# A quantised product with W_ff under a gated low-rank product: the work on the weights is spread differently over the engines, and two row tiles multiply during it

## The diff under test

The weight tile's second step, `wback`, goes from VectorE to GpSimd, and ScalarE evicts the whole transposed tile instead of one half. There is a third `wq` buffer, `wT` is laid out by groups of four weight tiles, and W tiles are loaded through four staging buffers of which the last tiles use two. As soon as a group g of 512 output columns is there, row tiles r = 0 and 1 are multiplied with it (`unit(r, g)`, evicted by `yunit`); the loop over rows begins at row 2. The matrices behind `W_b_rank` are multiplied into `W_c_model` (`wcm16`), no longer into `W_b_rank`, which is loaded as float16 (`wbr16`). GpSimd issues the W loads after those small matrices have come, and the loads of rows wait for W tiles. ScalarE's `xnorm` reads the row itself, with a scale and a bias that GpSimd computes (`power`); `v16` has one buffer, `xT` four and `y16` three. Cut to its core; lines of before that are left out stand above:

```diff
+R = 2
 NU = 6
-NX = 3
+NX = 4
+NY = 3
...
+SLOT = [0, 1, 2, 3] * 3 + [0, 1, 0, 1]
...
+UNIT = {(0, 0): 0, (1, 0): 1, (0, 1): 2, (1, 1): 3, (0, 2): 4, (1, 2): 5, (0, 3): 6, (1, 3): 7}
+LAST = [max(UNIT[r, g] for g in range(4)) + 1 for r in range(R)]
...
-        wT = sb("wT", [128, NT, D], F16)
+        wT = sb("wT", [128, 4, NT, 512], F16)
+        ub = [sb(f"ub{i}", [128, D]) for i in range(5)] + [uB5]
+        y16 = sb("y16", [128, NY, D], F16)
...
-        v16 = sb("v16", [128, 2, D], F16)
+        v16 = sb("v16", [128, D], F16)
+        wq = [wq0, wq1, sb("wq2", [128, D], F16)]
         xT = sb("xT", [128, NX, NT, 128], F16)
...
+        wbr16 = sb("wbr16", [128, NT, 64], F16)
...
-        wsm = sb("wsm", [64, 64])
-        wbrS = sb("wbrS", [128, NT, 64])
-        wbrT = sb("wbrT", [64, 4, 128])
+        wsmT = sb("wsmT", [64, 128])
...
+            sync.wait_ge(w_ld[1], 16)
             uload(0)
+            sync.wait_ge(w_ld[3], 16)
             uload(1)
             transpose(0)
+            sync.wait_ge(w_ld[0], 32)
+            uload(2)
             transpose(1)
-            uload(2)
             uload(3)
...
+            transpose(2)
+            sync.wait_ge(a_pre, 6)
+            uload(4)
+            sync.wait_ge(p_wt, NT)
+            uload(5)
+            for c in range(R + 1, C):
+                transpose(c)
+                if c + 3 < C:
+                    uload(c + 3)
...
-            scalar.dma_start(out=wbrS[:], in_=wbr_h.rearrange("(t p) n -> p t n", p=128)
-                             ).then_inc(wbr_ld, 16)
+            scalar.dma_start(out=ub[4][0:64, :], in_=wcm_h).then_inc(wcm_ld, 16)
...
             def quant(oc):
                 scalar.wait_ge(d_ws, 3 * oc + 3)
-                if oc >= 2:
-                    scalar.wait_ge(p_wt, oc - 1)
-                scalar.activation(out=wq[:, oc % 2, :], in_=stg[oc % NS][:], func=ACT.Identity,
+                if oc >= 3:
+                    scalar.wait_ge(p_wt, oc - 2)
+                scalar.activation(out=wq[oc % 3][:], in_=stg[SLOT[oc]][:], func=ACT.Identity,
                                   scale=wstat[:, oc, 2:3], bias=cst[:, 0:1]).then_inc(a_wq, 1)
             def wevict(oc):
                 scalar.wait_ge(p_wt, oc + 1)
-                scalar.activation(out=wT[:, 8:16, oc * 128:(oc + 1) * 128],
-                                  in_=tps[:, oc % 2, 8:16, :],
+                k = oc % 4
+                scalar.activation(out=wT[:, oc // 4, :, k * 128:(k + 1) * 128],
+                                  in_=tps[:, oc % 2, :, :],
                                   func=ACT.Identity).then_inc(a_we, 1)
...
             def xnorm(c):
-                scalar.wait_ge(d_v, c + 1)
+                scalar.wait_ge(g_nb, 2 * c + 2)
                 if c >= 2:
                     scalar.wait_ge(d_s, c - 1)
-                scalar.activation(out=xn[:, c % 2, :], in_=v16[:, c % 2, :], func=ACT.Identity,
-                                  scale=st(c, XS)).then_inc(a_xn, 1)
+                scalar.activation(out=xn[:, c % 2, :], in_=ub[c % NU][:], func=ACT.Identity,
+                                  scale=st(c, RS), bias=st(c, NB)).then_inc(a_xn, 1)
...
+            scalar.wait_ge(d_cst, 7)
             evict(4, wbsT[:], ffnps[:, 0:128].rearrange("p (a b) -> p a b", a=2))
...
+            evict(5, wsmT[:], ffnps[0:64, 512:640])
+            quant(0)
+            moments(0)
+            quant(1)
+            wevict(0)
+            quant(2)
+            evict(6, wcm16[:], ffnps[:])
+            wevict(1)
+            quant(3)
+            moments(1)
+            wevict(2)
+            quant(4)
+            wevict(3)
+            quant(5)
+            z2evict(0)
+            moments(2)
+            wevict(4)
+            quant(6)
+            wevict(5)
+            z2evict(1)
+            quant(7)
+            wevict(6)
+            quant(8)
+            wevict(7)
+            quant(9)
+            wevict(8)
+            quant(10)
+            wevict(9)
+            quant(11)
+            z2evict(2)
+            wevict(10)
+            quant(12)
+            moments(3)
+            wevict(11)
+            quant(13)
+            wevict(12)
+            quant(14)
+            wevict(13)
+            quant(15)
+            wevict(14)
+            wevict(15)
+            scalar.wait_ge(a_wq, NT)
             xnorm(0)
-            for c in range(C):
+            zevict(0)
+            silu(0)
+            xnorm(1)
+            zevict(1)
+            xnorm(2)
+            for c in range(R, C):
                 zevict(c)
-                if c >= 1:
-                    silu(c - 1)
+                silu(c - 1)
...
-                    vector.wait_ge(x_tr[(c - 2) % NX], ring(c - 2, NX))
-                    vector.wait_ge(a_xn, c - 1)
+                if c >= 1:
+                    vector.wait_ge(x_tr[(c - 1) % NX], ring(c - 1, NX))
                 vector.wait_ge(d_sm, 4 * c + 4)
-                vector.tensor_scalar(out=v16[:, c % 2, :], in0=ub[c % NU][:], scalar1=st(c, NM),
+                vector.tensor_scalar(out=v16[:], in0=ub[c % NU][:], scalar1=st(c, NM),
...
+            def yevict(c, done, bank, col, n):
+                vector.wait_ge(p_ffn, done)
+                vector.scalar_tensor_tensor(out=yslice(c, col, n),
+                                            in0=ffnps[:, bank * 512:bank * 512 + n],
+                                            scalar=st(c, XS), in1=brep[:, col:col + n],
+                                            op0=ALU.mult, op1=ALU.add).then_inc(d_y, 1)
+            def yunit(r, g):
+                yevict(r, UNIT[r, g] + 1, UNIT[r, g] % 3, g * 512, 512)
...
+            wscale(0)
+            wscale(1)
+            wscale(2)
+            rowmax(0)
+            wscale(3)
+            scaled(0)
+            wscale(4)
+            rowmax(1)
+            wscale(5)
+            rnd(0)
+            scaled(1)
+            wscale(6)
+            wscale(7)
+            yunit(0, 0)
+            rnd(1)
+            rowmax(2)
+            wscale(8)
+            yunit(1, 0)
+            scaled(2)
+            wscale(9)
+            wscale(10)
+            yunit(0, 1)
+            wscale(11)
+            yunit(1, 1)
+            rnd(2)
+            wscale(12)
+            wscale(13)
+            wscale(14)
+            yunit(0, 2)
+            wscale(15)
+            yunit(1, 2)
+            rowmax(3)
+            scaled(3)
+            yunit(0, 3)
+            ssum(0)
+            yunit(1, 3)
+            ssum(1)
+            gate(0)
+            for c in range(R, C):
+                if c > R:
                     yhalf(c - 1, 1)
                 ssum(c)
-                if c >= 1:
-                    gate(c - 1)
+                gate(c - 1)
...
+            for h in range(2):
+                col = 512 + 64 * h
+                tensor.matmul(ffnps[0:64, col:col + 64], wcrS[:, 0, :], wbsT[:, 0, :],
+                              start=True, stop=False)
+                mm = tensor.matmul(ffnps[0:64, col:col + 64], wcrS[:, 1, :], wbsT[:, 1, :],
+                                   start=False, stop=True)
+                if h == 1:
+                    mm.then_inc(p_pre, 1)
             def wtile(oc):
-                tensor.wait_ge(d_wd, oc + 1)
+                tensor.wait_ge(g_wd, oc + 1)
...
+            def unit(r, g):
+                k = UNIT[r, g]
+                tensor.wait_ge(d_rnd, r + 1)
+                tensor.wait_ge(a_we, 4 * g + 4)
+                if k >= 3:
+                    tensor.wait_ge(d_y, k - 2)
+                for t in range(NT):
+                    mm = tensor.matmul(ffnps[:, (k % 3) * 512:(k % 3 + 1) * 512], xT[:, r, t, :],
+                                       wT[:, g, t, :], start=(t == 0), stop=(t == NT - 1))
+                    if t == NT - 1:
+                        mm.then_inc(p_ffn, 1)
...
+            tensor.wait_ge(a_pre, 5)
+            tensor.wait_ge(wcm_ld, 16)
+            for og in range(4):
+                mm = tensor.matmul(ffnps[:, og * 512:(og + 1) * 512], wsmT[:],
+                                   ub[4][0:64, og * 512:(og + 1) * 512], start=True, stop=True)
+                if og == 3:
+                    mm.then_inc(p_pre, 1)
+            wtile(0)
+            wtile(1)
+            wtile(2)
+            wtile(3)
+            z2(0, 0)
+            wtile(4)
+            unit(0, 0)
+            z2(1, 0)
+            wtile(5)
+            unit(1, 0)
+            wtile(6)
+            wtile(7)
             wtile(8)
...
+            unit(0, 1)
+            wtile(9)
+            unit(1, 1)
+            z2(2, 0)
+            wtile(10)
+            wtile(11)
+            wtile(12)
+            unit(0, 2)
+            wtile(13)
+            unit(1, 2)
+            wtile(14)
+            wtile(15)
+            unit(0, 3)
+            tensor.wait_ge(a_wq, NT)
+            z3(0, 2)
+            unit(1, 3)
+            z3(1, 2)
+            for c in range(R, C):
+                z3(c, c)
...
```

(286 more changed lines are left out.)

## The program it belongs to

```python
xn = layernorm(x)                                  # x: 8 x 4096 x 2048
state = butterfly(xn @ W_b_rank @ W_b_state, A)    # ranks 64, then 256 states
s = state @ W_c_rank @ W_c_model + D_vec * xn
w_scale = max(abs(weight), axis=1) / 127           # weight: 2048 x 2048
w_q = round(weight / w_scale)
x_scale = max(abs(xn), axis=2) / 127
x_q = round(xn / x_scale)
g = silu((x_q @ w_q.T) * x_scale * w_scale + bias)
out = x + s * g
```

## Baseline

| | |
|---|---|
| median of 3 runs | 622.8 us (621.92 to 623.04) |
| the profiled execution | 623.77 us |
| its span, slowest core | 622.2 us (cores 619.2 to 622.2) |
| TensorE matmul busy | 539.9 us, 87% |
| VectorE, ScalarE, GpSimd busy | 489.3, 376.7 and 63.1 us |

### Its profile

One profiled execution on the slowest core, in us unless ns is written; L12 is line 12 of the kernel. 1 busy time (PEld: TensorE's weight loads), 2 busy tenths in 40 slices (PEclk: granted clock), 3 DMA queues, 4 the chain that ended last, 5 costly groups with the idle time before them and its releaser, 6 DMA issues.

```text
span 622.2 us, 8623 instructions; the slowest of 8 cores (619.2 to 622.2 us)
## 1 busy us (share of the span) xinstructions
PE 539.9 (87%) x3008; PEld 263.6 (42%) x3008; DVE 489.3 (79%) x534; ACT 376.7 (61%) x334; POOL 63.1 (10%) x89
## 2 busy tenths in 40 slices
PE   0327384599999999999999999999999999999990
PEld 0126353444444444444444444444444444444440
DVE  0677887678888888888888888888888888888653
ACT  0277667766666666666666666666666666666321
POOL 3011110001111111111111111111111111101000
PEclk9985567699999999999999999999999999999996
DMA  8838596146556565556556565555555555533411
GB/s 233 249 135 166 190 282 241 68 89 172 174 173 172 170 170 170 169 170 170 170 169 171 170 183 173 175 176 173 177 174 173 177 172 176 170 101 103 102 67 69
DMA packets 80764, 102.41 MB, mean 165 GB/s; under 512 B 70290, under 2 KB 70354, under 8 KB 70482
## 3 DMA queue, kind: packets, MB, share of 16 engines
q1 hardware_dynamic: 71168, 50.34, 32.7%
q0 software_dynamic: 7136, 50.87, 22.6%
q10 hardware_dynamic: 2418, 0.66, 0.5%
HBM read 52.05 MB, written 33.55 MB: 138 GB/s over the span
## 4 chain that ended last, share of the span: by engine, by line
PE 83%; DVE 8%; DMA 3%; issue 3%; ACT 2%; DVEq 0%; ACTq 0%; POOLq 0%
PE ffnps L506 72%; PE zps L495 4%; DVE wstat L318 4%; PE zps L484 3%; DMA wcrS<-Wcr 3%; PE tps L472 2%; DVE stats L340 1%; DVE wq L329 1%; DVE wT L335 1%; PE ffnps L527 1%; DVE ub L397 0%; ACT zs L235 0%; ACT wq L195 0%; ACT wT L200 0%; DVE wbsB L309 0%
## 5 line engine op out<-in xcount | busy, mean ns | idle before, releaser
L506 PE MATMUL ffnps<-wT,xT 128*128 128x512 f16 x2048 | 456.4, 381 | 0.0
L506 PEld LDWEIGHTS ffnps<-wT,xT 128*128 128x128 f16 x2048 | 199.1, 98 | 239.6 <-issue 5.1
L235 ACT ACTIVATE zs<-zps,stats 128x1024 f16<-128x1024 f32 x64 | 67.8, 1111 | 165.8 <-PE zps L495 165.8
L376 DVE SCALAR_TENSOR_TENSOR y<-ffnps,stats,brep 128x1024 f16<-128x1024 f32 x64 | 82.0, 1281 | 21.3 <-PE ffnps L506 21.2
L340 DVE TENSOR_REDUCE stats<-q 128x1 f32<-128x2048 f32 x32 | 72.9, 2277 | 8.9 <-ACT q L213 8.9
L397 DVE TENSOR_TENSOR ub<-zs,ub 128x2048 f32<-128x2048 f16 x32 | 73.4, 2293 | 3.7 <-DVE zs L394 0.5
L241 ACT ACTIVATE y<-y 128x2048 f16<-128x2048 f16 x32 | 61.1, 1908 | 11.7 <-DVE y L376 11.7
L213 ACT ACTIVATE q<-ub,stats 128x2048 f32<-128x2048 f32 x32 | 64.2, 2005 | 3.0
L220 ACT ACTIVATE xn<-v,stats 128x2048 f16<-128x2048 f16 x32 | 63.6, 1987 | 0.0
L210 ACT ACTIVATE q<-ub 128x2048 f32<-128x2048 f32 x32 | 61.1, 1909 | 0.1
L472 PE MATMUL tps<-ident,wq 128*128 128x128 f16 x256 | 28.1, 298 | 36.9 <-DVE wq L329 36.7
(11 more groups left out here) (64 smaller groups left out, 204.2 us busy)
## 6 DMA issues: line engine op xcount, KB each, us to landing
ub<-u SPq DMA_DIRECT2D x32, 1024.0 KB, 7.1
out<-ub POOLq DMA_DIRECT2D x32, 1024.0 KB, 4.2
stg<-Wff POOLq DMA_DIRECT2D x16, 1024.0 KB, 10.5
wbrS<-Wbr ACTq DMA_DIRECT2D x1, 512.0 KB, 26.8
wcm<-Wcm POOLq DMA_DIRECT2D x2, 256.0 KB, 17.9
xT<-v SPq DMA_TRANSPOSE x32, 4.5
wbsA<-Wbs ACTq DMA_DIRECT2D x1, 64.0 KB, 11.8
wcrS<-Wcr ACTq DMA_DIRECT2D x1, 64.0 KB, 18.1
```

The source lines that it names most:

```text
L235: scalar.activation(out=zs[:, c % 2, h * 1024:(h + 1) * 1024], in_=zps[:, h * 1024:(h + 1) * 1024], func=ACT.Identity, scale=st(c, XS)).th ...
L376: vector.scalar_tensor_tensor(out=y16[:, c % 2, h * 1024:(h + 1) * 1024], in0=ffnps[:, h * 1024:(h + 1) * 1024], scalar=st(c, XS), in1=bre ...
L506: mm = tensor.matmul(ffnps[:, og * 512:(og + 1) * 512], xT[:, c % NX, t, :], wT[:, t, og * 512:(og + 1) * 512], start=(t == 0), stop=(t == ...
```

## Timing with the edit

New time over old: 1.0951, so slower.

The changed kernel takes 681.88 us (median of 4 runs, 681.08 to 683.07) against 622.92 us beside it: 1.0951 times as long, 95% interval 1.0929 to 1.0972. The profiled execution took 682.27 us, its slowest core 680.4.

A forecast was written before the change was run, and what follows sets the result against it. The prediction took TensorE to bound the kernel from the first undisturbed row tile. One row saved and row 2 beginning near 134 where row 1 began at 132.45 gave 622.8 - 15.35 + 1.6 = 609 us, range 601 to 619.

The forecast's parts named there:

- The loop over rows is left alone: Loop over row tiles: the change does not touch it; TensorE bounds it and a row costs 15.35 us.
- One row less is left after the weights: After the weight stage: three quarters of rows 0 and 1 are done between weight tiles, saving one row, 15.35 us.
- The weight stage goes at the pace of ScalarE: Weight stage: ScalarE evicts (about 2.04 us) and quantises (2.09) each tile, 66 us for 16 tiles, 84 with moments and small evictions.
- GpSimd's scaling back takes 2.3 to 4.6 us: Weight stage, per tile: estimated without a row, from the pace of VectorE's maximum, 2.3 us, to twice that.
- The strongest way to slower: Weight stage: GpSimd's scaling back takes 6 us or more, weights end near 140, time about 630 us; slower had chance 0.12.
- The last eviction ends at 121 us, and row 2 begins 13 us behind it: End of weight stage: two units, z3, two evictions and a silu follow, so row 2 begins near 134, against row 1's 132.45.
- all waiting in the weight stage: Weight stage: ScalarE would end at 116 us if it never waited; with waits and delayed transposes, the last eviction at 121.
- near 32: Weight stage: the assumed start, in us, of ScalarE's work of quantising and evicting.

## Review

### Why the prediction was wrong

Forecast were 609 us, a gain of 14; measured were 681.88 us, a loss of 59.

The main cause of the loss is the price of one operation: scaling the quantised weights back takes 7.15 us for 128x2048 on GpSimd (median 7.16 in the changed kernel) where VectorE took 0.753. Moved alone into the kernel before, it raised the time from 623.52 to 677.42 us; with it put back on VectorE and all else kept, the changed kernel took 620.15. So the move alone costs 53.9 us and the rest of the change alone gains 3.4; that makes a loss of 50.5, and some 8.5 of the 59 us come only where both meet. In the changed kernel sixteen of these operations are 116.7 us of the 164.3 between the first one's start (20.74 us) and the last one's end (185.0); in the rest GpSimd waited 17.0 us for ScalarE's quantising and 14.4 us for row statistics, and issued loads and small operations.

Step by step:

- The loop over rows is left alone: right. A row costs 15.35 us before and after.
- One row less is left after the weights, 15.35 us: right as a term, though the first row of the loop now costs 17.0 us. It follows two units (products of rows 0 and 1 with 512 columns of weights) and a wait of 3.40 us, and its first half takes 8.36 us against 7.07 for that of a later row. From 160 to 200 us, where TensorE was busy for 14.75 of the 40 us, the granted clock averaged 0.62, a mixture of its two levels; from 220 us on it is full. In the kernel before, the slower half belonged to row 0 (9.08 us).
- The weight stage goes at the pace of ScalarE, which evicts and quantises at 2.04 + 2.09 us a tile: the sizes nearly held (1.87 and 2.09), the role did not. ScalarE's evictions stood idle for 59.4 us until transposes had ended, and the transposes 92.0 us until GpSimd had.
- GpSimd's scaling back takes 2.3 to 4.6 us: this step failed. No trace showed it, the guess was taken from VectorE's maximum over as many numbers (2.28 us), and it is 7.15. The length goes with the columns: 3.70 us for 1024, so 3.4 ns for each further one, which leaves some 0.25 us fixed (an estimate from these two lengths). The strongest way to slower had been named rightly, 6 us or more on GpSimd, but sized at 630 us, at 12 us for two tiles; in fact the operations stood in a row on one engine, with waits and small work between them, at over 10 us for each tile.
- The last eviction ends at 121 us, and row 2 begins 13 us behind it: this failed also, without GpSimd. With the scaling back on VectorE the last eviction ended at 129.3 and row 2 began 14.7 us behind it. With GpSimd scaling only half the columns (3.70 us, inside the forecast's range; the right half of the weights was left out) it ended at 143.5, and the kernel took 636.1 us. So the sum was too low even where its own price held: it gave all waiting in the weight stage 5 us. With the scaling back on VectorE ScalarE began to quantise at 18.4 us, not near 32, and still ended later, since it waited 31.4 us: 16.5 for rows to be loaded, 10.2 for transposes and 4.7 for the scales of the weights. The longest wait, 14.4 us, was for the first row, whose load begins only when the second W tile has come and which ScalarE, in its order, needs ahead of the second quantising. Which of these waits sets the end was not tried alone and stays open.

That the loads of W stood behind the scaling back in GpSimd's order was a weaker cause: with ScalarE issuing twelve of them the kernel took 675.53 us, 6.4 less than the changed kernel.

A second price of the move lies on VectorE. Its timeline in the changed kernel:

```profile
69.23 6.74 DVE L419 TENSOR_SCALAR xT<-xT 128x2048 f16<-128x2048 f16 x1 [3.11 <-PE ffnps L563]
...
76.32 8.13 DVE L412 TENSOR_SCALAR v<-ub,stats 128x2048 f16<-128x2048 f32 x1
84.38 2.27 DVE L380 TENSOR_REDUCE wstat<-stg 128x1 f32<-128x2048 f32 x1
```

and GpSimd's over the same time:

```profile
68.24 7.18 POOL L685 TENSOR_SCALAR wq<-wq,wstat 128x2048 f16<-128x2048 f16 x1
...
76.21 7.16 POOL L685 TENSOR_SCALAR wq<-wq,wstat 128x2048 f16<-128x2048 f16 x1
```

The rounding of a row, 0.69 us elsewhere, lasts until just behind the end of GpSimd's operation (75.42), and so does its scaling, 1.35 us elsewhere (GpSimd ends at 83.37); the maximum keeps its 2.28 us throughout. It goes the other way too: where VectorE's scaling began first (at 49.63 and at 169.38 us), it kept its 1.35 us, and GpSimd's operation, started 0.3 us later, took 8.08 us instead of 7.15. The Trainium skill (SBUF — State Buffer, Who interferes with whom) says that the two engines share a pair of ports as an exclusive lock, that VectorE's `tensor_scalar` can need it and that `tensor_reduce` never does. The trace agrees on who is held and who is not; the ports themselves it does not show.

This blocking is a small part of the 59 us. GpSimd's series can have lost by it only the waits that follow VectorE's held operations (5.02 and 2.55 us) and the two lengthened ones of its own (0.93 us each), some 9 us at most (an estimate). With the scaling back moved alone, GpSimd's own operations filled 13 x 7.15 = 93 us of the last 104, from 65.1 to 169.5 us.

### What to carry to other kernels

Before work is moved to an engine that has no row for it in the trace, measure that operation there by itself: here one unmeasured price, 7.15 us where at most 4.6 had been assumed, decided the sign, and a share of 10% busy said nothing of it. An engine with idle time is a help only if its operation, times the tiles that must pass through it one by one, is shorter than the stage (16 x 7.15 = 114 us against a stage of 89 us from 29.3 to 118.3). Work placed between the tiles of a stage brings its own waits, loads and transposes, into the order of every engine: the row taken off the loop was worth 15.35 us, and with the scaling back kept on VectorE 3.4 us of it were left.

### What the runs showed of the hardware

- GpSimd's `tensor_scalar` (subtract, then multiply by a value per partition, float16 in and out) takes 7.15 us for 128x2048 and 3.70 us for 128x1024. That is 3.1 times VectorE's plain maximum over as many numbers (2.28 us) and 9.5 times the 0.753 us of the same operation on VectorE. The Trainium skill (GPSIMD Engine Reference, 4.1 Engine selection) calls elementwise operations with one input roughly line-rate on GpSimd; for this operation the measurement says otherwise.
- VectorE's rounding and scaling of a row (`tensor_scalar`), begun while GpSimd's operation ran, took 6.74 and 8.13 us instead of 0.69 and 1.35, while its maximum did not change. Where VectorE's scaling began first, GpSimd's operation took 8.08 us instead of 7.15.
